# Macaron block with routed experts: the routing of the last three pairs of tiles is moved to other units of the last attention batch, and GpSimd's clearing and last power are moved between its scatters

### What is the reference?

```python
def _L0_ffn_ref(x, w_gate, w_shared_up, w_shared_down, w_up, w_down):
    TOPK, CAP = 6, 128
    x_flat = x.reshape(-1, C)                       # 2048 tokens, C = 256, E = 64
    su = x_flat @ w_shared_up
    y_s, g_s = jnp.split(su, 2, axis=-1)
    shared = jax.nn.silu(g_s) * y_s @ w_shared_down
    scores = jax.nn.sigmoid(x_flat @ w_gate)
    _, topk_idx = jax.lax.top_k(scores, TOPK)
    w = jnp.take_along_axis(scores, topk_idx, axis=-1)
    w = w / w.sum(-1, keepdims=True)
    flat_e = topk_idx.reshape(-1)
    oh = jax.nn.one_hot(flat_e, E, dtype=jnp.int32)
    pos = jnp.take_along_axis(jnp.cumsum(oh, axis=0), flat_e[:, None], axis=1)[:, 0] - 1
    valid = pos < CAP
    x_disp = jnp.zeros((E, CAP, C), x.dtype).at[flat_e, pos].set(x_flat[token_ids], mode='drop')
    ...                                             # up, silu gate, down for each expert
    routed = (y_ts.reshape(N, TOPK, C) * w[:, :, None]).sum(axis=1)
    return (shared + routed).reshape(B, T, C)

x = x + 0.5 * _L0_ffn_ref(_layernorm(x), ...)
x = x + _L0_attn_ref(_layernorm(x), ...)            # 16 heads, causal, and 4 memories
x = x + 0.5 * _L0_ffn_ref(_layernorm(x), ...)
```

### Which lines change?

In the last batch, pair 5 is routed in units 5 and 6 (two steps in each) and placed in units 7 and 8; before, it was routed in units 6 to 9 and placed in units 10 and 11. The variance of pair 6 is computed in unit 6 and no longer in unit 10. Pair 6 is normalised, turned and projected in units 9 to 11, in bank 7; before, behind the batch, in banks 6 and 2. Its routing steps come right behind the batch, and its placing ahead of the last residual. GpSimd clears the hidden tile ahead of pair 5's scatters, and computes the last power and shift between the scatters of tiles 12 and 13.

```diff
@@ GpSimd
+                    if b == B:
+                        pool.wait_ge(combined, 2 * B)
+                        g.memset(comb_flat[:, 0:2 * EG * P], 0.0).then_inc(hbig_zero, 1)
                     if b >= 3:
                         dispatch_pair(b - 3)
-                pool.wait_ge(combined, 2 * B)
-                g.memset(comb_flat[:, 0:2 * EG * P], 0.0).then_inc(hbig_zero, 1)
+                c = EARLY // 2 - 1
+                pair_dispatchable(c)
+                scatter(2 * c, rowp[c % 2][:, 0, :])
                 reciprocal_deviations(NT - 2, NT)
                 pool.wait_ge(negated, 3)
                 shifts(NT - 2, NT)
-                dispatch_pair(EARLY // 2 - 1)
+                scatter(2 * c + 1, rowp[c % 2][:, 1, :])
@@ ScalarE
-                    if n == 10 and pair:
+                    if n == (8 if last else 10) and pair:
                         copy_pair_shT(b - 2, bank[7])
+                    if last and n == 10:
+                        copy_pair_xT(b - 1, bank[7])
+                    if last and n == 11:
+                        copy_pair_proj(b - 1, bank[7])
...
                 copy_o(B - 1, 0)
-                copy_pair_xT(c)
                 copy_o(B - 1, 1)
-                copy_pair_proj(c, bank[2])
+                copy_pair_shT(c, bank[3])
                 act.wait_ge(mixT_psum, B)
                 a.activation(mixT[:].rearrange("p c t -> p (c t)"), bank[7][:], ACT.Copy).then_inc(mixT_ready, 1)
-                copy_pair_shT(c, bank[3])
@@ VectorE
-                    if pair and 6 <= n < 10:
+                    if pair and not last and 6 <= n < 10:
                         pair_route(b - 2, u, n - 6)
-                    if n == 10 and not first:
+                    if last and 5 <= n < 7:
+                        pair_route(b - 2, u, 2 * (n - 5))
+                        pair_route(b - 2, u, 2 * (n - 5) + 1)
+                    if n == (6 if last else 10) and not first:
                         variance(2 * (b - 1), 2 * b)
-                    if pair and n == 11:
+                    if pair and n == (8 if last else 11):
                         pair_place(b - 2, bank[7], u)
+                    if last and n == 9:
+                        pair_normalise(b - 1, 1 - u)
...
+                for step in range(4):
+                    pair_route(c, c % 2, step)
                 pair_add(c - 1, bank[7])
-                pair_normalise(c, c % 2)
                 finalise(B - 1, 0)
                 finalise(B - 1, 1)
-                for step in range(4):
-                    pair_route(c, c % 2, step)
+                pair_place(c, bank[3], c % 2)
                 residual(B - 1)
                 variance(2 * (B - 1), 2 * B)
                 negate(2 * (B - 1), 2 * B)
-                pair_place(c, bank[3], c % 2)
                 pair_add(c, bank[0])
@@ TensorE
-                    if pair and n == 10:
+                    if pair and n == (7 if last else 10):
                         pair_places(b - 2, b)
+                    if last and n == 9:
+                        pair_turn(b - 1, 1 - u, True)
+                    if last and n == 10:
+                        pair_project(b - 1, b)
...
                 turn_p(UNITS * B - 1, UNITS - 1)
+                pe.wait_ge(pair_proj, 3 * LAST + 3)
                 pair_shared_down(LAST - 1)
                 values(B - 1, 1, UNITS - 2)
                 values(B - 1, 1, UNITS - 1)
-                pair_turn(LAST, LAST % 2, True)
                 turn_o(B - 1, 0)
-                pair_project(LAST, B)
                 turn_o(B - 1, 1)
+                pair_places(LAST, B)
                 pe.wait_ge(pair_added, LAST)
                 mix_job(B - 1, True)
                 out_job(B - 1)
-                pair_places(LAST, B)
                 pair_shared_down(LAST)
```

More of the change, by code:

```diff
@@ L588, in dispatch_pair, with pair_dispatchable @@
                     number_pair(c + 1)
+                pair_dispatchable(c)
+                for t in range(2):
+                    scatter(2 * c + t, rowp[c % 2][:, t, :])
+            def pair_dispatchable(c):
                 pool.wait_ge(pair_ids, c + 1)
@@ L593, in dispatch_pair @@
                 pool.wait_ge(table_set, 128)
-                for t in range(2):
-                    scatter(2 * c + t, rowp[c % 2][:, t, :])
             moe_first()
@@ L777, in copy_v, with copy_pair_xT @@
                  .then_inc(v_ready, 1)
-            def copy_pair_xT(c):
+            def copy_pair_xT(c, src=bank[6]):
                 act.wait_ge(pair_xT_psum, c + 1)
-                a.activation(xT[:].rearrange("p t c -> p (t c)"), bank[6][:], ACT.Copy).then_inc(pair_xT, 1)
+                a.activation(xT[:].rearrange("p t c -> p (t c)"), src[:], ACT.Copy).then_inc(pair_xT, 1)
             def copy_pair_proj(c, src):
@@ L1575, in pair_turn @@
                 pe.wait_ge(pair_xn, 2 * c + 2)
+                out_ = bank[7] if last_pair(c) else bank[6]
                 if last_pair(c):
-                    pe.wait_ge(mem_used, 4 * B)
+                    pe.wait_ge(pair_slot_used, c)
+                    pe.wait_ge(pair_shT, c)
                 elif last_batch:
@@ L1584, in pair_turn @@
                     for j in range(CC):
-                        last = m.transpose(bank[6][:, C * t + P * j:C * t + P * j + P], rowp[u][:, t, P * j:P * j + P],
+                        last = m.transpose(out_[:, C * t + P * j:C * t + P * j + P], rowp[u][:, t, P * j:P * j + P],
                                            ident[:])
@@ L1589, in pair_project @@
             def pair_project(c, b):
-                out_ = bank[2] if last_pair(c) else bank[7]
+                out_ = bank[7]
                 pe.wait_ge(pair_xT, c + 1)
-                if last_pair(c):
-                    pe.wait_ge(pt_ready, UNITS * B)
-                else:
+                if not last_pair(c):
                     pe.wait_ge(mixT_ready, b)
@@ L1605, in pair_places @@
                 out_ = bank[3] if last_pair(c) else bank[7]
-                if not last_pair(c):
+                if last_pair(c):
+                    pe.wait_ge(pt_ready, UNITS * B)
+                else:
                     pe.wait_ge(wo_used, b)
```

### What did one profiled run look like?

One profiled execution on the slowest core, in us unless ns is written; L12 is line 12 of the kernel. 1 busy time (PEld: TensorE's weight loads), 2 busy tenths in 40 slices (PEclk: granted clock), 3 DMA queues, 4 the chain that ended last, 5 costly groups with the idle time before them and its releaser, 6 DMA issues.

```text
span 733.6 us, 11994 instructions
## 1 busy us (share of the span) xinstructions
PE 549.1 (75%) x3762; PEld 415.4 (57%) x3797; DVE 439.4 (60%) x1387; ACT 292.1 (40%) x681; POOL 338.9 (46%) x386
## 2 busy tenths in 40 slices
PE   3655999996537989989899898999875069997100
PEld 3643999973335664756557474666543049996000
DVE  5993354534437585776868687677564036654098
ACT  3751233430225563646546464656541013443000
POOL 5105777505743506046555760423347715777500
PEclk9976699998857999999999999999995579999555
DMA  9992487633555958575766936170213357772398
GB/s 354 371 308 82 130 245 232 209 136 86 123 135 131 313 157 257 194 198 186 182 222 166 276 127 159 56 184 37 75 56 112 136 181 216 246 246 107 129 421 331
DMA packets 78522, 137.76 MB, mean 188 GB/s; under 512 B 8144, under 2 KB 63760, under 8 KB 76560
## 3 DMA queue, kind: packets, MB, share of 16 engines
q1 hardware_dynamic: 63120, 89.60, 39.5%
q0 software_dynamic: 15360, 47.65, 20.1%
HBM read 69.77 MB, written 67.45 MB: 187 GB/s over the span
## 4 chain that ended last, share of the span: by engine, by line
PE 34%; DVE 25%; POOL 19%; issue 11%; DMA 8%; ACT 3%; SPq 0%; POOLq 0%; ACTq 0%; DVEq 0%
PE bank L1687 8%; POOL xg L508 5%; POOL table L486 5%; POOL comb L522 4%; POOL ytab L549 4%; PE bank L1556 4%; PE bank L1543 4%; PE bank L1492 3%; PE bank L1475 3%; PE bank L1533 2%; DVE negmax L1109 2%; DMA comb<-yslot,slot 2%; DMA ytab<-ysb,IDX 2%; PE bank L1640 2%; PE bank L1466 2%
## 5 line engine op out<-in xcount | busy, mean ns | idle before, releaser
L749 ACT ACTIVATE Pr<-bank,negmax 128x128 f32<-128x128 f32 (+1 forms) x256 | 90.6, 422 | 155.6 <-DVE negmax L1109 155.4
L522 POOL DMA_INDIRECT comb<-yslot,slot x96 | 92.8, 967 | 51.4 <-issue 28.2
L486 POOL DMA_INDIRECT table<-xg,slot x84 | 84.2, 1002 | 47.3 <-issue 28.5
L508 POOL DMA_INDIRECT xg<-xtab,IDX x64 | 61.1, 955 | 58.3 <-DVE IDX L1006 39.1
L549 POOL DMA_INDIRECT ytab<-ysb,IDX x64 | 62.0, 968 | 39.9 <-DVE IDX L1019 21.0
L1109 DVE TENSOR_REDUCE negmax<-bank 128x2 f32<-128x512 f32 (+1 forms) x96 | 65.8, 686 | 23.9 <-PE bank L1536 16.9
L1543 PE MATMUL bank<-ident,Pr 128*128 128x128 f32 x384 | 61.0, 283 | 20.0 <-ACT Pr L749 18.6
L1492 PE MATMUL bank<-wdn,comb 128*128 (+1 forms) x256 | 63.0, 389 | 6.1 <-DVE ysb L1051 4.6
L1687 PE MATMUL bank<-mems,rest_sigma 128*128 128x512 f32 x128 | 65.0, 633 | 2.4 <-ACT V L776 2.4
L1475 PE MATMUL bank<-wup,xdT 128*128 (+1 forms) x512 | 64.3, 282 | 0.0
L1475 PEld LDWEIGHTS bank<-wup,xdT 128*128 128x128 f32 x512 | 63.5, 202 | 0.0
(11 more groups left out here) (280 smaller groups left out, 1064.6 us busy)
## 6 DMA issues: line engine op xcount, KB each, us to landing
ytab<-zrow SPq DMA_DIRECT2D x16, 768.0 KB
table<-zrow SPq DMA_DIRECT2D x8, 1316.0 KB, 12.7
xg<-table SPq DMA_DIRECT2D x16, 658.0 KB, 4.6
yslot<-ysb SPq DMA_DIRECT2D x16, 512.0 KB, 3.6
thirds<-part SPq DMA_DIRECT2D x16, 384.0 KB, 3.0
rows<-ytab SPq DMA_DIRECT2D x8, 768.0 KB, 9.4
wup<-w_up SPq DMA_DIRECT2D x1, 4096.0 KB, 18.0
rows<-thirds SPq DMA_DIRECT2D x8, 384.0 KB, 4.9
```

Source lines behind the costliest of these rows:

```text
L486: g.indirect_dma_start(out=table[:, :], out_offset=bass.IndirectOffsetOnAxis(slot[:, t, k:k + 1], 0), in_=rows_, in_offset=None).then_inc( ...
L508: g.indirect_dma_start(out=xg[gi % 2][:, e, 0:C + E], out_offset=None, in_=xtab[:, :], in_offset=bass.IndirectOffsetOnAxis(IDX[:, n:n + 1] ...
L522: g.indirect_dma_start(out=comb[:, t, k, :], out_offset=None, in_=yslot[:, :], in_offset=bass.IndirectOffsetOnAxis(slot[:, 2 * b + t, k:k ...
L749: last = a.activation(Pr[n % 2][:, w * i:w * i + w], bank[n % 2][:, w * i:w * i + w], ACT.Exp, bias=negmax[n % 2][:, i:i + 1])
```

### What were the times without the change?

| | |
|---|---|
| time, median of 3 runs | 735.21 us (733.79 to 735.25) |
| the profiled execution's own time | 735.79 us |
| its span in the trace | 733.6 us |
| TensorE (PE) busy | 549.1 us, 75% |
| VectorE (DVE) busy | 439.4 us, 60% |
| GpSimd (POOL) busy | 338.9 us, 46% |
| ScalarE (ACT) busy | 292.1 us, 40% |
| scatters into the table (L486), 84 of them | 84.2 us busy, 1002 ns each |
| TensorE busy from 575 to 592 us | 0.00 us |

### What did the forecast say?

GpSimd's scatter issue was taken as the bound: first scatter 6.4 us earlier, about 2.5 us given back in a hole, last dozen 4.1 us earlier, a little perhaps lost to the longer batch; 731.4 us, range 729.3 to 734.3.

### What happened to the run time?

Slower: a run takes 0.54% more time than it did.

The changed kernel takes 738.34 us (median of 9 runs, 736.86 to 740.53), the kernel before 734.99 us in the same comparison (9 runs). The ratio is 1.0054, 95% interval 1.004 to 1.0067: about 3.4 us slower. The profiled executions have spans of 736.4 and 733.6 us. The page of the changed kernel has nearly the same busy sums: TensorE 549.2 us, VectorE 438.8, ScalarE 292.3, GpSimd 338.2. No work came or went; what changed is its order.

The account below looks back on a forecast made before the run.

Parts of the forecast that it names:

- What bounds the stretch: From 541.71 us on, GpSimd's issue of scatters was taken to bound the kernel, all 36 on the chain of waits.
- The start of the row: Pair 5's first scatter on GpSimd was to come at about 535.3 us, 6.4 us earlier.
- the earlier placing: Pair 5 placed after unit 8's row maximum, at 528.84 us, not unit 11's, at 538.49: 9.65 us earlier.
- routing ahead of row maxima: Estimated 1.6 us off the earlier start, as ScalarE and the matmul engine wait for row maxima now behind routing.
- the wait for ScalarE's copy: Estimated 1.7 us off the earlier start, as placing must wait for ScalarE's copy behind the exponentials.
- The seventh pair's slots: Pair 6's slots, due at 550.7 us for GpSimd's next scatters, were expected at about 549 us.
- its way to the other side: Tail growth from the pair inserted in units 9 and 10: slots about 557, 737.4 us; slower by over 0.2%, chance 0.06.
- the growth of the last batch: A little of the 4.1 us gained at the last dozen scatters was allowed for the longer last batch.
- The hole before the last pair: Six scatters, 7.7 us, against 10.2 us from shift to last pair's slots: about 2.5 us of 6.4 given back.

### Why was the prediction wrong?

I forecast 731.4 us, 3.8 us faster, and it became 738.3 us, 3.4 us slower, outside the range. "Pair 5", "pair 6" and "the last pair" are the pairs of tiles that the change moves; the prediction calls pairs 5 and 6 the sixth and the seventh. The mark is the start of pair 5's projection on TensorE in unit 4 of the last batch; each trace is counted from its own.

- What bounds the stretch. The prediction said that all 36 of GpSimd's scatters stand on the path that sets the end. That held for the last 24. Pair 5's twelve left the path: in the changed kernel it runs through the last batch to pair 6's slots, and joins GpSimd only at 557.6 us.
- The start of the row. It was to move 6.4 us: 9.65 us for the earlier placing, less 1.6 for routing ahead of row maxima and 1.7 for the wait for ScalarE's copy. Counted from the mark it moved 6.5 us; unit 8's row maximum came 1.7 us later, and the way from the row maximum ahead of the placing to the first scatter grew from 3.2 to 4.7 us. This step held in each of its terms.
- The step that failed: "The seventh pair's slots are due at 550.7; I expect them at about 549." They were done at 556.7 us, which is 9.2 us later than forecast when counted from the mark. GpSimd had finished pair 5's scatters at 548.8 and stood idle until 557.6. Nothing of the gain at the row's head could pass that wait. The prediction had named this as its way to the other side, slots at about 557 and 737.4 us, but gave the whole slower side 0.06.
- Why it failed. The prediction gave no working for the 549. The kernel before had these slots at 557.1 us, so they had to come 8 us earlier. The new order behind the batch did shorten the way from unit 11's row maximum to the slots, from 18.6 to 9.7 us, 8.9 us less. What was mis-sized is the growth of the last batch: 549 leaves about 1 us for it (an estimate: 557.1 less 8.9 is 548.2), and unit 11's row maximum came 10.1 us later, counted from the mark. That ate the whole gain, and the slots came 1.1 us later than before. An earlier start alone could not help, since the kernel before had almost no slack at this wait: GpSimd had finished pair 5's scatters, the clearing, the power and the shift at 558.8, only 1.8 us after the slots were there.
- The hole before the last pair. Six scatters cannot hide the last pair's chain from the shift to its slots; I priced it at 10.2 us and it took 10.3, with a hole of 3.2 us. The slots were followed by the first scatter after 1.0 us and not 1.4. The sizes held, but all of it began 6.8 us later than I had it, or 8.3 us counted from the mark, since the shift is computed behind pair 6's first tile.

The main cause of the slowdown, and of the miss, is the growth of the last batch, and the largest part of that is two waits of TensorE in program order. Turning (transposing) and projecting pair 6 were put ahead of the memory products of units 9 and 10. TensorE stood 2.87 and 2.26 us for VectorE's normalising and ScalarE's copy, while the memory products, whose sums stand ahead of the next row maximum in VectorE's program, were held back. With the same work put behind those products the kernel took 733.3 us in place of 738.3, 1.8 us less than the kernel before, and unit 11's row maximum came 4.5 us earlier. Of the 10.1 us that the batch grew, then, 4.5 are this order. About 1.4 of these are a stretch at the lower clock behind the first stop, by the difference to another trace that has the same stop at full clock. Another 2.5 us are the rest that pair 6's work brings, by the difference to a kernel that has none of it in the batch, and 3.0 the early routing and placing of pair 5: with that and GpSimd's new order, but nothing of pair 6 in the batch, the maximum came 3.0 us later than before. These 1.4, 2.5 and 3.0 are differences of single traces.

The two other parts were each a loss by themselves. With pair 5 early alone the kernel took 739.1 us, 4.1 more than before: GpSimd waited 9.4 us for the variance of the last batch and 1.4 us more for pair 6's slots, both delayed by a longer batch. With GpSimd's order alone it took 737.4 us, 2.4 more, because the last pair's 10.4 us chain began behind six scatters and had only six to hide behind. In the whole change the same hole stands: from pair 6's slots to the last dozen it took 20.4 us where the kernel before took 17.8. So against the kernel before, the last dozen's 3.7 us are 1.1 us of later slots and 2.6 us of GpSimd's order, and that order pays only if pair 6's slots come over 2.6 us earlier. With the memory products first they came 3.4 us earlier, and the last dozen 0.7. Putting the power and shift back ahead of both of pair 6's tiles was no way out: the kernel then took 744.8 us, because the last batch's variance, ready at 563.5 us in the changed kernel and at 555.5 in the kernel before, now held up all twelve scatters. Whether an order exists that keeps the early slots and has no hole was not tried.

### What carries over to other kernels?

Before pricing an earlier start of a serial row of work, look for the next gate inside that row, and read its slack: here it was under 2 us, so most of the early start could only turn into idle time. Work moved into a pipelined loop can cost more than its length when it stands ahead of jobs that the other engines feed on. Here the same work behind those jobs made the kernel 5.1 us faster, though that work stands on the path to the slots. And a chain hidden behind a row of work is to be counted from its own start: moving that start into the middle of the row halves what hides it.

### What was not expected of the hardware?

The same idle time of TensorE was answered differently. Ahead of the turning of unit 6's exponentials, all kernels with pair 5 early stood about 2.33 us. In the whole change, with the memory products first, and with pair 5 early and GpSimd's new order together, the four transposes behind it took 0.66 us. With pair 5 early alone they took 1.11 and the memory product 2.67 us for 1.88; the granted clock from 525 to 532 us was 0.77, where the kernel that had GpSimd's new order as well had 1.00. With the power ahead of both tiles they took 1.12. In the kernel with pair 5 early alone the dip put the batch about 1.5 us behind that of the kernel that had GpSimd's new order as well. The stops of 2.87 us ahead of pair 6's turning did the same: 1.11 us for the transposes behind one in the changed kernel, 0.66 with the power ahead of both tiles. These are single traces, and what decides between the two is not shown.

In the trace of pair 5 early alone one VectorE operation on 16 elements per partition took 1.69 us, where its like took 0.23 in the kernel before. VectorE's timeline:

```profile
549.62 0.26 DVE L1169 RECIPROCAL rl<-bank 128x16 f32<-128x16 f32 x1 [1.14 <-PE bank L1568]
549.91 1.69 DVE L1170 TENSOR_SCALAR rl<-rl,gt 128x16 f32<-128x16 f32 x1
551.64 0.42 DVE L1172 TENSOR_TENSOR mix<-bank,rl 128x256 f32<-128x256 f32 x1
```

It ended at 551.60. GpSimd was issuing a scatter until 550.60, and its clearing ran from 550.59 to 551.57. With GpSimd's order alone the clearing ran from 536.78 to 537.72 beside two VectorE operations that add up memory products, and these took their usual 0.48 us each. One such meeting doesn't show that the clearing held the operation up, and it wasn't tried.
